# Turned probability planes widened from half precision by two GpSimd-issued transfers instead of ScalarE and VectorE

## The diff under test

The two widening operations leave ScalarE and VectorE. GpSimd, after it has scaled the probabilities of head g and before it makes their low plane, issues two converting transfers, `turned` (half precision, 128 x 1664) to `pT` (32 bits), the high plane first. A converting transfer does not scale, so the factor 2^-15 moves to the split of the attend's sum (`zT_hi` on ScalarE, `zT_lo` on VectorE). The semaphores of `pT` now count 16 per transfer. The first transfer of each pair waits until the attend that reads the old `pT` is done.

```diff
         def turn_probs(g):
             if g > 0:
-                sp.wait_ge(pT_hi_ready, g)
+                sp.wait_ge(pT_hi_ready, 16 * g)
             sp.wait_ge(half_hi_ready, g * TT + TT)
             turn(0, turned_hi_landed)
             if g > 0:
-                sp.wait_ge(pT_lo_ready, g)
+                sp.wait_ge(pT_lo_ready, 16 * g)
             sp.wait_ge(half_lo_ready, g * TT + TT)
             turn(1, turned_lo_landed)
...
+        def cast(heads):
+            if heads >= BEHIND:
+                pool.wait_ge(ring_filled, USE["z", heads - BEHIND] + 1)
+            for s, landed, ready in ((0, turned_hi_landed, pT_hi_ready), (1, turned_lo_landed, pT_lo_ready)):
+                pool.wait_ge(landed, 16 * heads)
+                pool.dma_start(pT[s][:, :, :], turned[s][:, :, :]).then_inc(ready, 16)
...
             if g > 0:
-                pool.wait_ge(turned_lo_landed, 16 * g)
+                cast(g)
             for n, i in enumerate(BLOCK_ORDER):
                 pool.wait_ge(half_hi_ready, g * TT + n + 1)
...
         for g in range(HEADS):
             slot(g)
+        cast(HEADS)
         gate_up_lo(3)
...
-        def pT_hi(heads):
-            act.wait_ge(turned_hi_landed, 16 * heads)
-            act.activation(pT[0][:, :, :], turned[0][:, :, :], ACT.Copy,
-                           scale=1.0 / PROB_SCALE).then_inc(pT_hi_ready, 1)
...
-                    hi(("z", g - BEHIND), zT[0][:, :])
+                    hi(("z", g - BEHIND), zT[0][:, :], 1.0 / PROB_SCALE)
...
-            if not ahead:
-                pT_hi(g)
...
-            if g > 0 and ahead:
-                pT_hi(g)
...
-        def pT_lo(heads):
-            dve.wait_ge(turned_lo_landed, 16 * heads)
-            dve.tensor_scalar(pT[1][:, :, :], turned[1][:, :, :], 1.0 / PROB_SCALE, None,
-                              ALU.mult).then_inc(pT_lo_ready, 1)
...
-                lo(("z", g - BEHIND), [t[:, :] for t in zT])
+                lo(("z", g - BEHIND), [t[:, :] for t in zT], 1.0 / PROB_SCALE)
...
-            if g > 0:
-                pT_lo(g)
...
         def attend(g):
 
-            pe.wait_ge(pT_hi_ready, g + 1)
-            pe.wait_ge(pT_lo_ready, g + 1)
+            pe.wait_ge(pT_hi_ready, 16 * g + 16)
+            pe.wait_ge(pT_lo_ready, 16 * g + 16)
```

More of the change, by code:

```diff
@@ L574, in z_hi @@
         def z_hi(g):
-            hi(("z", g), zT[0][:, :])
+            hi(("z", g), zT[0][:, :], 1.0 / PROB_SCALE)
         tail = Names()
-        tail.z_hi, tail.pT_hi, tail.take_out = z_hi, pT_hi, lambda: take_out(LAST, out_T_last)
+        tail.z_hi, tail.take_out = z_hi, lambda: take_out(LAST, out_T_last)
         return tail
@@ L782, in z_lo @@
         def z_lo(g):
-            lo(("z", g), [t[:, :] for t in zT])
+            lo(("z", g), [t[:, :] for t in zT], 1.0 / PROB_SCALE)
         tail = Names()
-        tail.z_lo, tail.pT_lo, tail.gate_up_lo = z_lo, pT_lo, gate_up_lo
+        tail.z_lo, tail.gate_up_lo = z_lo, gate_up_lo
         return tail
@@ L1167, in first_batch @@
             silu_of(0, 0, 2)
-            tail.pT_hi(HEADS)
             magnitude(0, 0, 2)
@@ L1319, in first_batch @@
             statistics(1)
-            tail.pT_lo(HEADS)
             hidden(0, 0, 3, reused=False)
```

## The program it belongs to

```python
def attention(h):                    # h: layernorm(x) * (1 + ca) + sa
    q, k, v = (h @ Wq.T, h @ Wk.T, h @ Wv.T)   # each (8, 512, 16, 128)
    scores = clip(einsum('bqhd,bkhd->bhqk', q, k) / sqrt(128), -1024, 1024) + alibi_and_causal_mask
    attn = softmax(scores)
    z = einsum('bhqk,bkhd->bqhd', attn, v)
    return einsum('bqhd,ohd->bqo', z, Wo.reshape(256, 16, 128))
x = x + ga * attention(layernorm(x) * (1 + ca) + sa)
h = layernorm(x) * (1 + cb) + sb
x = x + gb * (two_of_four(silu(h @ w_gate) * (h @ w_up)) @ w_down)
```

## Where the time went without the edit

| what | value |
|---|---|
| median of 3 runs | 1575.84 us (1573.39 to 1576.22) |
| the profiled execution | 1574.19 us, span 1572.1 us |
| PE / PEld busy | 1529.8 (97%) / 1333.8 (85%) |
| DVE / ACT / POOL busy | 1313.6 (84%) / 1131.6 (72%) / 973.5 (62%) |
| share of the chain that ended last | PE 84%, DVE 7%, ACT 5%, issue 2%, POOL 1%, DMA 1% |
| widening of the high plane, ACT L499 | 128 times, 204.3 us, mean 1596 ns |
| widening of the low plane, DVE L711 | 128 times, 179.4 us, mean 1401 ns |
| DMA queue q1 | 143.18 MB, 46.6% of 16 engines' span |

### Profiler output for the unedited kernel

How to read it: one execution, slowest core, us unless ns; L and a number is a source line. 1 busy time by engine, 2 the same in 40 slices (tenths; PEclk the granted TensorE clock), 3 DMA queues, 4 the chain that set the end, 5 groups by cost and what they waited for, 6 DMA issues and landing times.

```text
span 1572.1 us, 25673 instructions
## 1 busy us (share of the span) xinstructions
PE 1529.8 (97%) x8368; PEld 1333.8 (85%) x8368; DVE 1313.6 (84%) x2815; ACT 1131.6 (72%) x2517; POOL 973.5 (62%) x1216
## 2 busy tenths in 40 slices
PE   6899999999999999999999999999999989999996
PEld 5788888888888888888888888888888868888885
DVE  6788888888888888888888888888888866888876
ACT  5677787778777877787777778777878865555552
POOL 5566766776676667666766676667667743544453
PEclk9999999999999999999999999999999999999998
DMA  8454565555554655464646545554657530111100
GB/s 283 82 80 87 88 123 90 90 88 114 89 98 89 117 95 88 88 115 88 96 85 123 95 88 112 90 91 90 133 95 135 102 113 27 41 54 41 41 14 27
DMA packets 458613, 144.81 MB, mean 92 GB/s; under 512 B 435440, under 2 KB 449776, under 8 KB 458480
## 3 DMA queue, kind: packets, MB, share of 16 engines
q1 hardware_dynamic: 458480, 143.18, 46.6%
HBM read 25.70 MB, written 8.39 MB: 22 GB/s over the span
## 4 chain that ended last, share of the span: by engine, by line
PE 84%; DVE 7%; ACT 5%; issue 2%; POOL 1%; DMA 1%; SPq 0%; DVEq 0%; ACTq 0%
PE ring L814 44%; PE ring L888 14%; PE out_ps L902 10%; PE ring L1412 10%; PE out_ps L1424 5%; ACT probs L528 1%; DVE probs L724 1%; ACT half_hi L493 1%; PE ring L1373 1%; POOL half_lo L426 1%; DVE beats L1270 1%; DVE probs L730 1%; ACT zT_hi L475 0%; DVE kT_lo L697 0%; DVE pT_lo L711 0%
## 5 line engine op out<-in xcount | busy, mean ns | idle before, releaser
L426 POOL TENSOR_TENSOR half_lo<-probs,half_hi 128x512 f16<-128x512 f32 (+3 forms) x512 | 498.7, 1005 | 15.5 <-DMA turned_lo<-half_lo 11.5
L420 POOL TENSOR_SCALAR probs<-probs,row_inv 128x512 f32<-128x512 f32 (+3 forms) x512 | 266.6, 541 | 389.7 <-DVE row_inv L733 389.7
L528 ACT ACTIVATE probs<-probs,neg_max 128x512 f32<-128x512 f32 (+3 forms) x512 | 284.7, 556 | 272.2 <-DVE neg_max L730 271.7
L730 DVE CUSTOM_DVE_ANT_0 probs<-probs,key_rel 128x512 f32<-128x512 f32 (+3 forms) x512 | 268.5, 543 | 55.9 <-DVE probs L724 1.2
L724 DVE TENSOR_SCALAR probs<-ring 128x512 f32<-128x512 f32 (+1 forms) x384 | 227.2, 592 | 2.9 <-PE ring L814 1.5
L493 ACT CAST half_hi<-probs 128x512 f16<-128x512 f32 (+3 forms) x512 | 207.6, 457 | 3.5 <-DMA turned_hi<-half_hi 2.6
L499 ACT ACTIVATE pT_hi<-turned_hi 128x1664 fp32r<-128x1664 f16 x128 | 204.3, 1596 | 0.0
L1084 POOL TENSOR_TENSOR kept_lo<-hid,kept_hi 128x512 fp32r<-128x512 f32 x64 | 104.3, 1656 | 148.4 <-ACT kept_hi L1148 148.4
L711 DVE TENSOR_SCALAR pT_lo<-turned_lo 128x1664 fp32r<-128x1664 f16 x128 | 179.4, 1401 | 0.7 <-DMA turned_lo<-half_lo 0.4
L814 PE MATMUL ring<-kT_hi,qT_hi 128*128 128x512 f32 (+3 forms) x512 | 168.5, 329 | 6.5 <-DVE kT_lo L697 6.3
L814 PE MATMUL ring<-kT_lo,qT_hi 128*128 128x512 f32 (+3 forms) x512 | 166.1, 324 | 0.0
(11 more groups left out here) (158 smaller groups left out, 4074.8 us busy)
## 6 DMA issues: line engine op xcount, KB each, us to landing
xin<-x SPq DMA_DIRECT2D x8, 512.0 KB, 4.8
out<-y_out SPq DMA_DIRECT2D x8, 512.0 KB, 2.9
attn_T<-out_T SPq DMA_DIRECT2D x7, 512.0 KB, 3.9
x<-x SPq DMA_DIRECT2D x7, 512.0 KB, 3.9
attn_in<-attn_T SPq DMA_DIRECT2D x7, 512.0 KB, 4.8
wq_raw<-wqT SPq DMA_DIRECT2D x4, 512.0 KB, 9.6
wk_raw<-wkT SPq DMA_DIRECT2D x4, 512.0 KB, 10.2
wv_raw<-wvT SPq DMA_DIRECT2D x4, 512.0 KB, 10.8
```

What stands on the lines that cost most here:

```text
L420: pool.tensor_scalar(blk, blk, row_inv[:, n:n + 1], PROB_SCALE, ALU.mult, ALU.mult).then_inc(probs_ready, 1)
L426: pool.tensor_tensor(half[1][:, cols], probs[:, AREA[i]:AREA[i] + WIDTH[i]], half[0][:, cols], ALU.subtract).then_inc(half_lo_ready, 1)
L528: act.activation(blk, blk, ACT.Exp, bias=neg_max[:, i:i + 1], scale=-1.0, accum_out=row_sum[:, n:n + 1]).then_inc(exp_done, 1)
L730: dve.tensor_tensor_reduce(blk, blk, key_rel[:, S - WIDTH[i]:S], -SLOPE[h], 3e38, ALU.add, ALU.min, neg_max[:, i:i + 1]).then_inc(max_read ...
```

## Measured

The kernel now needs 11.7% more time.

| what | before | after |
|---|---|---|
| median | 1574.62 us (4 runs, 1572.71 to 1576.22) | 1757.9 us (4 runs, 1756.81 to 1758.42) |
| ratio to before | 1 | 1.1167, 95% interval 1.1149 to 1.1185 |
| span of the profiled execution | 1572.1 us | 1755.6 us |
| PE busy | 1529.8 us | 1577.0 us |

The page of the changed kernel: busy time by engine; the DMA queues (packets, MB, share of 16 engines' span); the chain that ended last; and issues with KB each and the median us to landing.

What follows compares the result with a forecast made beforehand. TensorE was taken as the limit in the heads, at 9.36 us each; late landings less the earlier softmax gave net 1.8 us x 128 heads = 230 us, so 1810 us was predicted, range 1670 to 2040.

Steps and rivals of the forecast that it cites:

- No gain from the freed engines: Attention heads: the 1.60 and 1.40 us per head leaving ScalarE and VectorE were already hidden, giving back next to nothing.
- The landing of the pair: Before each attend: both casts need 2.5 us start plus 4.8 us bytes, 7.3 us at best, nearer 8 with issue time.
- The 360 GB/s: Most the DMA engines move, read from last-stage loads and stores (36 GB/s at share 0.10); 852 KB take 2.4 us.
- The two-head rule: At an attend TensorE lacks 4 to 5 us; only scores two heads on are held up, so 2.0 to 2.4 count.
- 3.15 had been free: From the scaled probabilities (704.65 us) to the first attend matmuls reading the converted planes (707.80): 3.15 us are free.
- The freed VectorE: Softmax of each head: VectorE without its conversion may start it earlier and give back up to 0.7 us.
- The second ring: Next transpose waits until the cast has read the plane, landing 4.3 us after issue: 7 + 4.3 = 11.3 us per head.
- The DMA engines near full: With the added transfers in the heads, the DMA engines' share, 0.55 before, comes near full.

## Looking back

### Why the prediction was right, and which of its terms were off

The kernel went from 1574.62 to 1757.9 us. I had forecast 1810 us, between 1670 and 2040: a loss of 230 us, where 183 were measured.

**The main cause.** TensorE waits at the attend of nearly every head (94 of 101 from 100 to 1200 us) for the landing of the second of two converting transfers. GpSimd issues them only when the probabilities are scaled, at 704.16 and 704.77 us in one head; they take 3.7 and 5.2 us; the second lands at 709.97 and the attend starts at 710.01. From 100 to 1200 us the attends start 5.84 us (median) behind the end of the scaling, 3.27 before. TensorE's idle time ahead of the attends is 141.0 us, where it was 0.2 us before. The trace gives 10.89 us per head against 9.55, and 1.34 x 128 = 171 of the 183 us. Two runs pin it to this landing. With the first transfer moved ahead of the scaling, same bytes, the second landed in 3.7 us instead of 5.2 and the kernel took 1641.4 us. With 7 of 13 places transferred, and the same two issues, the second landed in 3.3 us and the kernel took 1632.4 us (one execution).

**No gain from the freed engines: right.** The prediction said that 1.60 and 1.40 us per head taken off ScalarE and VectorE were hidden and would give back next to nothing. ScalarE's share fell from 72 to 56% and VectorE's from 84 to 66% with no gain to the end, since TensorE had been busy 1097.16 of 1100 us in the heads.

**The landing of the pair: mis-sized.** The prediction worked it out as 2.5 us of start and twice 2.4 us of bytes, 7.3 us "at best" and nearer 8. Measured: 0.61 us between the issues and 5.2 us for the second, 5.8 us together. One transfer of 852 KB alone took 3.7 us, not 4.9. The second landed 0.61 + 5.2 - 3.7 = 2.1 us behind the first, so at about 852 / 2.1 = 400 GB/s; that leaves 3.7 - 2.1 = 1.6 us for the start of a transfer, an estimate, where the prediction had 2.5. The start is 0.9 of the 1.5 us by which 7.3 was too much. The 360 GB/s that I had taken for the most came from loads and stores of the last stage, and those were no bound for transfers within SBUF: one stretch of 4 us in the heads of the changed kernel moved 420 GB/s. The Trainium skill, "DMA: Bandwidth & Descriptors", section "Anatomy of one DMA — SWDGE (gpsimd) path", puts a transfer issued by GpSimd at about 2.0 us plus its bytes at 436 GB/s. That would be 4.0 us for 852 KB, an estimate from the page's figures; this trace has 3.7 and agrees within a tenth.

**The two-head rule held once the landing is right.** The prediction let only half of what TensorE lacks at an attend count per head, as a late attend holds up only the scores two heads on. Of the 5.8 us, 3.15 had been free: 2.65 us are lacking, and half of it is 1.3 us per head, beside the measured 1.34. The agreement is partly luck, as two further terms pull in opposite ways and nearly cancel. The freed VectorE did start the softmax earlier, as the prediction said it might. In one head, with the first scores matmul and the first clip before and then after, the clip came 2.29 us behind and then 0.95:

```profile
705.90 0.39 PE L814 MATMUL ring<-kT_hi,qT_hi 128*128 128x512 f32 x1
...
708.19 0.67 DVE L724 TENSOR_SCALAR probs<-ring 128x512 f32<-128x512 f32 x1
```
```profile
707.44 0.39 PE L807 MATMUL ring<-kT_hi,qT_hi 128*128 128x512 f32 x1
...
708.39 0.69 DVE L719 TENSOR_SCALAR probs<-ring 128x512 f32<-128x512 f32 x1 [0.82 <-POOL half_lo L435]
```

Most heads gained less: from 100 to 1200 us the median went from 1.50 to 0.95 us, and half of that, some 0.3 us per head, is what came back by the two-head rule, an estimate, where the prediction allowed up to 0.7. The clip cannot come sooner at will, as it now waits for GpSimd's subtractions, which stand behind the 1.14 us of the two issues (31.5 us of waiting in all, 48 times). Against the gain, the matmuls' own time grew by 0.33 us per head (9.54 to 9.87), most of it in the attends. A part of that is the clock, which the prediction left out: after a wait of 2.19 us the granted clock fell to 0.78 of full speed for some microseconds, and a 128 x 512 matmul took 0.63 us instead of 0.39. Such slow matmuls stand in 14 of 100 heads, each behind a wait of 1.69 us or more.

**The second ring did not bind.** The prediction also saw a ring, converting transfer (cast), then transpose, then the next cast, close at 11.3 us per head. From 100 to 1200 us GpSimd waited for the low plane's transpose 2.9 us in all, in 4 of 101 heads, when it came to issue the cast. The ring was shorter: 5.2 us for the cast and 3.9 for the transpose, 9.1 us in a head of 10.89. That this second sum gave nearly the same loss as the first was no confirmation of it.

**The DMA engines near full: true, and not the cause.** Their share rose from 0.55 to 0.90. But with the first transfer issued early it rose to 0.97 while the time fell by 117 us, and in the changed kernel the transposes landed as before, after 4.0 and 3.9 us. When the kernel before got two transfers of the same size per head with nothing ordering them, the transposes took 6.7 and 5.2 us and the kernel 1816.5 us. That each transpose waits for its plane's cast may be what protects them in the changed kernel; it is not shown, since the added transfers also differed in writing to DRAM.

**The loss does not add up by halves.** With the low plane alone given to a transfer and the high one on ScalarE the kernel took 1631.1 us. With the high plane alone given to a transfer and the low one left on VectorE it took 1811.1 us, more than with both. There VectorE's conversion took 3.42 us instead of 1.40, and VectorE came to the next head's first clip 4.05 us (median) behind the first scores matmul instead of 1.50. With ScalarE in VectorE's place the same kernel took 1619.6 us, and the clip came at 0.95. So the conversion on VectorE is what made that half expensive. Why it took 3.42 us is open. It lay over GpSimd's subtractions, but so it did in the kernel before. The Trainium skill, "SBUF — State Buffer", section "Who interferes with whom", says that VectorE and GpSimd share a pair of ports as an exclusive lock, and that whichever of them issues first, VectorE with a `tensor_scalar` in a two-port mode or GpSimd, keeps it for the whole instruction. The kernel before agrees: begun 0.05 us ahead of a subtraction the conversion took 1.03 us (at 200.92 us), and begun 0.03 us behind one it took 2.02 (at 705.31). But in the half change, begun 0.07 us behind one, it took about 3.35, more than one subtraction to wait for explains. In the changed kernel, without the conversion, GpSimd's subtractions fell from 1005 to 815 ns.

**Left open.** One transfer per head still costs 46 to 57 us, and the early pair 67. In those the landing is late in some heads only, up to 7.0 us against a median of 3.7. I did not separate how much of that is the loads and stores of each batch. In the kernel with the early pair GpSimd also waited 229.9 us for attends before it could issue and scale, and what that cost is not known. How the 0.33 us of longer matmuls divides between the clock and the restart after a wait was not measured either.

### What to carry to other kernels

A transfer that takes over a hidden operation is judged by the time from the last thing that its issue waits for to the first thing that needs its landing; two transfers issued together land one behind the other, and the second landing counts. If one can be issued ahead of the work that does not feed it, do that first: here it gave back 117 of 183 us at the same bytes. Half of such a change need not cost half: the operation left on VectorE went from 1.40 to 3.42 us, and the half change lost more than the whole. Time the operation that stays behind as well.

### What the runs showed of the hardware

- A converting transfer within SBUF, half precision to 32 bits, 128 x 1664, issued by GpSimd, lands in 3.7 us (median); one issued 0.6 us behind another lands in 5.2. With 7 of 13 places: 2.8 and 3.3 us. GpSimd is held 0.53 to 0.61 us for an issue.
- Transposing transfers of 128 x 1664 half-precision values landed in 4.0 and 4.3 us; beside unordered transfers of 852 KB to DRAM in 6.7 and 5.2.
- VectorE's 128 x 1664 conversion, half precision to 32 bits, took 1.03 us when it began 0.05 us ahead of a GpSimd subtraction, 2.02 us when it began 0.03 us behind one, and 3.42 us on average in the kernel that gave only the high plane to a transfer.
- Behind some waits of TensorE of 1.69 us and more the granted clock fell to about 0.8 over stretches of 4 us, and a 128 x 512 matmul took 0.63 us instead of 0.39.
- A DMA share of 0.97 over 1100 us went together with a faster kernel than a share of 0.90.
